# Attention with a fused feed-forward: the first products of a block are put ahead of a max tile, and VectorE scales the old context one step later

## The edit

In `pe_block` the first tile of step 1 is made after the first half of step 0's products, where it stood before them. In `dve_block` the scaling of the old block's context moves from step 5 to step 6.

```diff
@@ dve_block
                     if s == 4 and b >= 1:
                         collect(b - 1)
-                    if s == 5 and b >= 1:
+                    if s == 6 and b >= 1:
                         normalise(b - 1)
@@ pe_block
                 tile(b, 0, 1)
                 ahead_scores(b, 1)
-                tile(b, 1, 0)
                 if ahead == 1:
...
                 if b >= 1:
                     pe.wait_ge(ev_a, b)
                 first_half(b, 0)
+                tile(b, 1, 0)
                 tile(b, 1, 1)
                 second_half(b, 0)
```

## The program it belongs to

```python
def attn(x, W_attn, W_out, b_out):          # x: 1 x 2048 x 256, already layer-normed
    qkv = x @ W_attn                        # 16 query heads of 16, 4 key heads of 16, 4 value heads of 64
    q, k = rope(q), rope(k)
    scores = einsum('bkgqd,bkld->bkgql', q, k) / 16 ** 0.5
    probs = softmax(scores, axis=-1)
    ctx = einsum('bkgql,bkle->bkgqe', probs, v)
    return ctx @ W_out + b_out
x = x + attn(layernorm(x), ...)
x = x + bitlinear(sigmoid(bitlinear(n, w1)) * bitlinear(n, w2), w3)   # n = layernorm(x), ternary weights
```

## Baseline

| | |
|---|---|
| median of 3 runs | 1161.5 us (1161.04 to 1162.31) |
| profiled execution | 1160.72 us, span 1158.9 us |
| TensorE (PE) busy | 1107.0 us, 96% |
| VectorE (DVE) busy | 1021.0 us, 88% |
| ScalarE (ACT) busy | 899.5 us, 78% |
| GpSimd (POOL) busy | 535.0 us, 46% |
| share of PE in the chain that ended last | 87% |
| pieces of that chain: eight products L1083, two scores L1074 | 0.46 us, 0.43 us |
| L761 (scaling of the context), mean of one | 749 ns |
| L822 (VectorE's subtraction), mean of one | 871 ns |

### One profiled run, no edit

How to read it: one execution, slowest core, us unless ns; L and a number is a source line. 1 busy time by engine, 2 the same in 40 slices (tenths; PEclk the granted TensorE clock), 3 DMA queues, 4 the chain that set the end, 5 groups by cost and what they waited for, 6 DMA issues and landing times.

```text
span 1158.9 us, 29895 instructions
## 1 busy us (share of the span) xinstructions
PE 1107.0 (96%) x11322; PEld 779.2 (67%) x11322; DVE 1021.0 (88%) x2291; ACT 899.5 (78%) x1239; POOL 535.0 (46%) x566
## 2 busy tenths in 40 slices
PE   4869999999999999999999999999999999788998
PEld 2427777777777777777777777777777776577654
DVE  5778999999999999999999999999999998868864
ACT  5478888888888888888888888888888889632442
POOL 3645555555555555555555555555555554540000
PEclk9979999999999999999999999999999999999999
DMA  6341111233310000000000000000000000000001
GB/s 188 107 116 34 27 34 33 36 38 39 69 53 27 2 2 2 2 2 16 2 2 2 2 2 2 1 3 2 2 1 2 2 2 2 2 1 1 1 23 51
DMA packets 24052, 27.15 MB, mean 23 GB/s; under 512 B 6628, under 2 KB 21156, under 8 KB 23588
## 3 DMA queue, kind: packets, MB, share of 16 engines
q1 hardware_dynamic: 23908, 25.24, 9.2%
HBM read 18.22 MB, written 6.82 MB: 22 GB/s over the span
## 4 chain that ended last, share of the span: by engine, by line
PE 87%; DVE 5%; ACT 4%; issue 2%; POOL 1%; DMA 0%; DVEq 0%; ACTq 0%; POOLq 0%
PE PS L1083 39%; PE PS L1074 18%; PE PS L1050 10%; PE PS L1060 10%; PE PS L1252 4%; PE PS L1214 2%; PE PS L1265 2%; PE PS L1203 1%; DVE KA L774 1%; DVE PR L822 1%; ACT PF L478 1%; ACT PF L565 1%; POOL PR L434 1%; PE PS L1023 0%; DVE AB L730 0%
## 5 line engine op out<-in xcount | busy, mean ns | idle before, releaser
L434 POOL TENSOR_TENSOR PR<-PF 128x448 f16<-128x448 f32 (+1 forms) x512 | 482.6, 943 | 456.4 <-DVE PR L822 456.4
L1083 PE MATMUL PS<-VP,PF 128*128 128x129 f16 x4096 | 559.6, 220 | 5.5 <-POOL PR L434 5.4
L1083 PE MATMUL PS<-VP,PR 128*128 128x129 f16 x4096 | 556.9, 219 | 0.0
L565 ACT ACTIVATE PF<-PS 128x1024 f32<-128x1024 f32 x512 | 523.9, 1024 | 6.3 <-PE PS L1074 6.2
L822 DVE TENSOR_TENSOR PR<-PF 128x576 f16<-128x576 f32 (+1 forms) x512 | 446.0, 871 | 48.2 <-ACT PF L565 46.3
L1083 PEld LDWEIGHTS PS<-VP,PR 128*128 128x128 f16 x4096 | 399.9, 98 | 101.3 <-issue 0.3
L1083 PEld LDWEIGHTS PS<-VP,PF 128*128 128x128 bf16 x4096 | 400.3, 98 | 54.2 <-POOL PR L434 9.6
L541 ACT ACTIVATE AB<-PS 128x512 f32<-128x512 f32 x512 | 306.7, 599 | 98.4 <-DVE MX L730 68.5
L730 DVE CUSTOM_DVE_ANT_0 AB<-PS,AB 128x512 f32<-128x512 f32 x512 | 348.2, 681 | 22.1 <-PE PS L1060 18.6
L1074 PE MATMUL PS<-QC,KA 99*128 99x512 bf16 x1024 | 306.1, 380 | 4.3 <-ACT PF L565 3.3
L1050 PE MATMUL PS<-KB,QC 96*128 96x512 bf16 x256 | 99.5, 389 | 10.1 <-DMA KB<-uv_parts 3.9
(11 more groups left out here) (122 smaller groups left out, 732.9 us busy)
## 6 DMA issues: line engine op xcount, KB each, us to landing
QC<-MPT SPq DMA_DIRECT2D x252, 0.8 KB
q_parts<-PT SPq DMA_DIRECT2D x8, 384.0 KB, 3.4
QC<-q_parts SPq DMA_DIRECT2D x24, 128.0 KB, 4.7
XS<-x_dram SPq DMA_DIRECT2D x4, 512.0 KB, 6.2
out_dram<-XS SPq DMA_DIRECT2D x16, 128.0 KB, 1.7
QC<-q_parts SPq DMA_DIRECT2D x48, 32.0 KB, 1.9
QC<-q_parts SPq DMA_DIRECT2D x24, 64.0 KB, 2.8
KA<-k_parts SPq DMA_DIRECT2D x6, 192.0 KB, 4.0
```

The source lines that it names most:

```text
L434: nc.gpsimd.tensor_tensor(PR[:, s % 4, 0:width], PF[:, s % 4, 0:width], PHI[:, s % 4, 0:width], ALU.subtract).then_inc(r_pool, 1)
L565: nc.scalar.activation(PF[:, s % 4, :].rearrange("p (k n) -> p k n", k=2), SCO[:, 2 * (s % 2):2 * (s % 2) + 2, :], ACT.Exp).then_inc(e_don ...
L1083: last = nc.tensor.matmul(ACC[:, i, :], p[:, s % 4, col:col + P], VP[:, 2 * s + k, kv_of(b), 0:ACCW], start=(s == 0 and k == 0 and i % 2 = ...
```

## Measured

New time over old: 0.9932, so faster.

The changed kernel took 1153.95 us (median of four runs, 1152.2 to 1155.37) against 1161.55 us before: a ratio of 0.9932, 95% interval 0.9919 to 0.9944. Run again beside the experiments it took 1154.85 us against 1161.77 us, ratio 0.9940 (0.9925 to 0.9955). So it is faster by 6.9 to 7.6 us, inside the predicted range.

What follows compares the result with a forecast made beforehand. The prediction took TensorE to set the pace between borders, with VectorE's releases limiting the gain. 62 blocks x 0.16 us = 10 us off the kernel before gave 1151.5 us, 0.9% less, range 1146.5 to 1157 us.

Steps and rivals of the forecast that it cites:

- The gap at the border: At each block border TensorE idles 0.21 us awaiting ScalarE's absolute value; eight products of the first half fill it.
- VectorE gives back part of it: VectorE's path does not shorten, so TensorE, moved up by 0.21 us, waits some 0.07 us in step 2.
- 0.16 us a block: From step 7's release at 532.49 and use at 532.71: about 0.16 us of a block's 14.51 us is kept.
- the stall in step 6: Moving the scaling behind step 5's maximum removes a small stall in step 6, 0.05 us in the block examined.
- The forecast of a delay in step 6: VectorE finishes step 6 0.4 us later, delaying step 7's second tile: 62 x 0.24 = 15 us, 1176 us.
- The prediction's wider gain: Over the 62 blocks with tiles, if VectorE also gains: 62 x 0.26 = 16 us.

## Afterwards

### Why the prediction was right, and what it left unsaid

**The gap at the border.** The prediction said that TensorE stands idle for 0.21 us at each border between two blocks, waiting for ScalarE's absolute value of a max tile, and that the first half of the new block's products can fill it, as GpSimd's part and the copied context are ready by then. That held. By distances of starts TensorE's gap there was 0.205 us before, and none is left.

**VectorE gives back part of it.** The prediction said that VectorE restarts from an exponential that hangs on the context copy, so that its releases do not move up with TensorE; it expected a wait of about 0.07 us in step 2 and next to no slack in step 7. Measured were 0.073 us in step 2, and 0.05 us between VectorE's release and TensorE's start in step 7, where 0.22 us had been. That last release is what limits the gain: it comes 12.51 us after the context copy before and after the change, and TensorE, which used it 12.73 us after the copy, now uses it after 12.56 us, having waited 0.02 us for it. The prediction took its 0.16 us a block from this release, and that held.

**The main cause of the gain is the pair of edits, not the order at the border.** Before, TensorE's second max tile of step 6 already started 0.04 us late, right on VectorE's release. With TensorE's new order alone, and the scaling of the context left in step 5, the kernel took 1162.2 us against 1161.77 us: the gaps of a block were 0.205 + 0.043 us before and 0.073 + 0.173 us with it, the same sum in other steps. With the later scaling alone it took 1158.81 us, since only the 0.043 us and about a hundredth more went (0.054 us a block). With both it took 1153.95 to 1154.85 us, and over 60 blocks the gain was 9.14 us where the parts alone gave 0.0 and 3.25. The scaling stood between VectorE's restart after the border and its release for step 6. Before, that release came 8.68 us after the restart; with the scaling behind it, it comes after 8.35 us. The 0.33 us are less than the scaling's 0.76 us, as the subtraction that took its place beside GpSimd grew from 0.74 to 1.10 us, but they are enough for TensorE to come 0.14 us earlier and still find 0.21 us of slack. The prediction named the stall in step 6 and put 0.05 us on it, and its sum had it right, but it spoke of the scaling as a small item beside the gap. It did not say that without it nothing is gained. The size came out by the prediction's own path, but the weights that it gave to the two edits were wrong: the reordering alone, its main item, gained nothing.

**The forecast of a delay in step 6.** The prediction's way to a slower kernel (1176 us) was that the scaling, now ahead of the last subtraction, makes VectorE finish step 6 later by 0.4 us. It did not. The subtraction for step 6 grew to 1.10 us, as it now overlaps GpSimd, but the one behind the scaling shrank from 1.09 to 0.75 us, so the total stayed: 12.51 us from the context copy to the release for step 7 in both kernels.

**The size.** Predicted were 62 blocks x 0.16 us = 10 us. In the blocks it was 0.152 us x 60 = 9.14 us, so this term was right to a tenth. The medians show 6.9 to 7.6 us. In the two traces of the changed kernel the last block and what follows it gave back 1.4 and 1.6 us, with a granted clock of 0.68 to 0.75 in 6 us around the last context copy, where the trace of the kernel before had 1.00; that is the term the sum lacked. It is not a fixed price of the change, as only four of eight executions of the changed kernel had the lower mean clock that goes with this stretch (0.993 over the span, against 0.994); those four took 1154.9 to 1155.7 us, the other four 1152.2 to 1154.8 us, their median about 8 us under the kernel before. What is left of the difference lies within the spread of single executions. The first blocks started 2.1 us later in the profiled execution, most likely by chance: other executions, one with TensorE's old order and one with the old place of the scaling among them, started at 100.1 to 102.0 us too. The prediction's wider gain, 62 x 0.26 = 16 us, would have been 1145.5 us, which lies just outside its own range.

**What stays open.** The wait of 0.073 us in step 2 is read from the traces; no run took it away and kept the rest. By the rows, removing it alone would gain next to nothing, as TensorE already waits in step 7 for a release that it does not move; that is worked out, not run. Taking the maximum of step 1 before the subtraction did remove it, but brought a wait of 0.59 us in step 3 and 1191.5 us.

### What to carry to other kernels

A gap of the bounding engine that is filled is worth only what the slack of its suppliers later in the same period allows: go from the gap to the next releases of each supplier that does not move up with it, and look for the one that is already on time to the hundredth. Two edits can be worth nothing and 3 us alone and 9 us together, so a step that measures as no change may be half of a gain. What moving an operation is worth is not its duration: the scaling lasted 0.76 us and moved the release behind it by 0.33 us, as another operation then had to wait for GpSimd in its place. Read the length of a period from one instruction per period: here it repeated within 0.02 us in 59 of 60 blocks, where the total time of single runs spread over 3 us.

### What the runs showed of the hardware

VectorE's operations with two inputs in SBUF do not get through while GpSimd's subtraction runs that started before them, in all four sizes seen here. They end a fixed time after it: 0.03 us for 128 x 4 and 128 x 16 elements, 0.28 us for 128 x 256, and 0.61 us for 128 x 576 where GpSimd's subtraction had 0.25 us or more to go. The 128 x 4 subtraction took 0.25 us in the changed kernel, and 0.86 us with the maximum of step 1 put before the subtraction, when it started 0.10 us after GpSimd's 0.93 us operation; it ended 0.03 us after GpSimd did in both, so that even its 0.25 us was mostly a wait. The 128 x 576 subtraction took 0.75 us alone and 0.86 to 1.10 us in most blocks when GpSimd was running at its start. The scaling and the addition (128 x 256) took 0.76 us behind GpSimd in most blocks, and 0.41 us at their shortest. The maximum, whose one large input is in PSUM, took 0.68 to 0.69 us either way. The Trainium skill, "SBUF — State Buffer", section "Who interferes with whom", says that an instruction of VectorE with two SBUF inputs contends with a GpSimd instruction that reads SBUF, that the lock is exclusive, and that the order of issue decides which one blocks; these rows agree for the case that GpSimd came first. What was not expected is the price of a shift: moving one VectorE operation by one place put a tiny operation behind GpSimd's, and that cost 0.6 us a block.

The granted clock of TensorE fell to between 0.57 and 0.80 in windows of 2 to 3 us near the last context copy in four traces, all of kernels with TensorE's new order at the border and the whole sum of the context's two parts; it stayed at 1.00 in the four others, two with the old order and two that left out most of that sum. The last block took 17.4 to 17.7 us in the first four and 16.7 to 16.9 us in the others. The order does not decide it alone: over all executions the mean granted clock was 0.992 or 0.993, as in the traces with the low stretch, in four of eight of the changed kernel, in all four with the maximum of step 1 before the subtraction, in one of ten with each half of the change alone, and in three of 26 of the kernel before, though where in the span these last were lower is known from no trace. What makes it more frequent was not tried, and how much of it is chance is open.
